# A Mamba scan whose decays lie in PSUM, with one bank each for the B and C rows and 5 of 16 products by C on GpSimd

## The chip, the cores and the metric

The program runs on one core of a Trainium2 chip. The metric is the device time of one execution in microseconds. In the text PE is TensorE, DVE is VectorE, ACT is ScalarE, POOL is GpSimd and SP is SyncE, as in the profile.

## The reference

Two transformer-like layers on x of 8 x 256 x 128, fp32, each with modulated layernorms. Layer 0 has a Mamba block and a mixture of experts, layer 1 has attention with 16 heads and a mixture of experts. The change touches the Mamba block:

```python
A = -jnp.exp(A_log)                                   # [256, 16]
delta_p = softplus(delta @ dt_proj_w + dt_proj_b) @ adj
deltaA = jnp.exp(jnp.einsum('bld,dn->bldn', delta_p, A))
dBu = jnp.einsum('bld,bln,bld->bldn', delta_p, Bmat, xi)
def step(h, inputs):
    dA_t, dBu_t, C_t = inputs
    h = dA_t * h + dBu_t
    return (h, jnp.einsum('bdn,bn->bd', h, C_t))
...
y = jnp.swapaxes(ys, 0, 1) + xi * D
y = y * silu(res)
return y @ out_proj_w                                 # then x = x + ga * y
```

There are 256 inner channels (two halves h of 128 partitions) and 16 states n. All eight sequences are scanned.

## The kernel before

The 2048 tokens are cut into four chunks c of 512 (two sequences). After the projections, `dlt` holds delta_p, `u` holds delta_p * xi and `bc` the rows of B and C. The scan stage then does 16 states in each chunk. One state takes, on five queues:

- PE: `b_row` (L1298) and `c_row` (L1302) spread one row of B or C over 128 partitions with a matmul into a PSUM bank, banks 0 and 1 by turns for B, 2 and 3 for C. `sum_state` (L1311) adds the products of both halves into banks 4 and 5 (fp32, so two matmuls make four records of the trace, as elsewhere on PE in fp32; with n = 0 the D term, L1310, comes first). `out_proj` (L1334) projects the gated result into bank 6.
- ACT: copies the B row to SBUF (`bsb`, L655), then computes the decays exp(A * delta) of both halves (`dA`, L659, 128 x 510 each) into one of four buffers. Two of these lie in `modrow[1]`, which is unused until later.
- POOL: `dBu` = u * B (L455), 128 x 1024, both inputs in SBUF. Two of the four buffers lie in `modrow[1]` too.
- DVE: the scan (L885, `tensor_tensor_scan`) over 1024 elements, with decays and `dBu` from SBUF, and the product by C (L893, `times_c`), which reads the scan's result from SBUF and the C row from PSUM.

The order is written out by hand. DVE runs scan n+1 before product n. PE runs in `state(n)`: B row n+4, C row n+1, sums n-2. The loop over the chunks starts at state 8 of one chunk and ends at state 7 of the next: `gated` (L907, times the gate, PSUM and SBUF inputs) follows state 1 of the next chunk, `out_proj` is done in two pieces after states 3 and 4, and `add_mamba` (L912 times ga, L917 added to x) follows state 7. Each queue waits on semaphores: `bbp`/`bsb` (B row made / copied), `cbp`/`hc` (C row made / product done), `dA`, `dBu`, `scan`, `hsum` (sums done), `yg`, `outp`, `x_a`. `CREDIT` is a constant offset which lets the first uses of a ring pass. `lent` is `modrow[1]`, `pb` are the eight PSUM banks. Rings have four buffers (`n % 4`) except the rows' two banks each.

After the stage come a layernorm, the router, the experts, the attention and the second experts.

## Time and profile before

| | us |
|---|---|
| median of 3 runs | 851.38 (849.89 to 852.84) |
| the profiled execution | 854.07 |
| its span in the trace | 852.3 |
| first scan's start to last product's end | 101.05 to 388.28 |

| engine | busy over the span | busy from 101 to 389 us (288 us) |
|---|---|---|
| PE | 544.2 (64%) | 187.58 |
| DVE | 596.0 (70%) | 286.78 |
| ACT | 340.3 (40%) | 117.18 |
| POOL | 443.6 (52%) | 258.12 |

The scan stage takes a third of the program. There, DVE and POOL are busy nearly throughout. A busy engine is one with an instruction under way; whether this works or is held up is to be seen only by comparing durations of the same instruction.

### The profile page before, as it was taken

To read this page: it belongs to the slowest core of one execution; us is meant where nothing else is said; L and a number is where in the kernel's file an instruction comes from. 1 tells how busy PE (TensorE), PEld (TensorE's weight loads), DVE (VectorE), ACT (ScalarE), POOL (GpSimd) and SP (SyncE) were. 2 spreads that over 40 slices of the span, in tenths; PEclk is the share of its full clock that TensorE was granted. 3 is DMA by queue.
4 is the path that set the end of the run, shared out by engine and by line. 5 is a ranking of instruction groups with operands and counts; after the bars stand their busy time and mean duration, and the time that the engine had idled before them with its cause. 6 is when DMAs were issued, how large, how long until landed. Compare 5 with 4: busy or idle time off the path is not lost.

```text
span 852.3 us, 8730 instructions
## 1 busy us (share of the span) xinstructions
PE 544.2 (64%) x2508; PEld 296.3 (35%) x2508; DVE 596.0 (70%) x799; ACT 340.3 (40%) x614; POOL 443.6 (52%) x254
## 2 busy tenths in 40 slices
PE   1797357666667667566636993553898885049950
PEld 1333022223223223223415882321444435028840
DVE  7898499999999999996961332865788827402322
ACT  0788443434344344320322441321677763114420
POOL 9008899999797797972479203750000005420015
PEclk9998677999898789887566997665999995559985
DMA  8200000000000000000131751398235000415713
GB/s 242 88 1 0 0 0 2 0 0 0 0 0 0 0 0 0 1 0 0 40 127 52 203 161 53 109 175 195 40 48 69 2 2 0 152 52 155 212 46 90
DMA packets 58003, 49.39 MB, mean 58 GB/s; under 512 B 6064, under 2 KB 52592, under 8 KB 57968
## 3 DMA queue, kind: packets, MB, share of 16 engines
q1 hardware_dynamic: 47760, 40.83, 19.3%
q0 software_dynamic: 2048, 4.20, 1.6%
q10 hardware_dynamic: 8160, 3.93, 1.6%
q8 instruction: 17, 0.28, 0.1%
q14 instruction: 18, 0.15, 0.1%
HBM read 31.51 MB, written 17.30 MB: 57 GB/s over the span
## 4 chain that ended last, share of the span: by engine, by line
DVE 37%; PE 28%; issue 14%; POOL 9%; DMA 4%; ACT 4%; SPq 2%; DVEq 1%; POOLq 0%; ACTq 0%
DVE scr L885 10%; DVE hT L885 9%; PE pb L1387 7%; PE pb L1395 6%; POOL xs L486 3%; PE pb L1492 3%; DVE xn L808 3%; PE pb L1478 3%; DVE big L834 2%; POOL big L496 2%; PE pb L1311 2%; DVE big L814 2%; DVE stats L796 1%; ACT scr L759 1%; PE pb L1378 1%
## 5 line engine op out<-in xcount | busy, mean ns | idle before, releaser
L455 POOL TENSOR_TENSOR modrow<-big,scr 128x1024 f32<-128x1024 f32 x32 | 129.9, 4075 | 20.8 <-ACT scr L655 20.8
L455 POOL TENSOR_TENSOR scr<-big,scr 128x1024 f32<-128x1024 f32 x32 | 121.8, 3821 | 9.3 <-DVE scr L885 7.0
L885 DVE TENSOR_TENSOR_SCAN scr<-dA,scr 128x1024 f32<-128x1024 f32 x32 | 108.1, 3381 | 4.2 <-POOL scr L455 4.2
L885 DVE TENSOR_TENSOR_SCAN hT<-modrow 128x1024 f32<-128x1024 f32 x32 | 104.2, 3256 | 0.0
L496 POOL DMA_INDIRECT big<-ys,posi x32 | 31.0, 970 | 131.1 <-DMA ys<-big 122.0
L679 ACT ACTIVATE scr<-pb,big 128x256 f32<-128x256 f32 x120 | 50.2, 471 | 119.0 <-PE pb L1387 118.5
L655 ACT ACTIVATE scr<-pb 128x512 f32<-128x512 f32 x64 | 38.2, 596 | 145.0 <-PE pb L1298 145.0
L1141 DVE TENSOR_REDUCE mx<-pb 128x4 f32<-128x1024 f32 x64 | 77.0, 1216 | 24.3 <-PE pb L1461 23.2
L1302 PE MATMUL pb<-bc,pick 128*128 (+1 forms) x64 | 27.7, 432 | 96.4 <-DVE scr L893 62.1
L759 ACT ACTIVATE scr<-pb 128x512 f32<-128x512 f32 x128 | 71.2, 591 | 36.7 <-PE pb L1478 35.3
L1311 PE MATMUL pb<-scr,ident 128*128 128x512 f32 x128 | 73.3, 699 | 0.0
L1311 PE MATMUL pb<-xn,ident 128*128 128x512 f32 x128 | 71.5, 689 | 0.0
L1387 PE MATMUL pb<-scr,big 128*128 128x256 f32 x240 | 64.3, 416 | 2.6 <-DVE scr L1032 1.4
L1395 PE MATMUL pb<-scr,big 128*128 128x256 f32 x240 | 57.2, 382 | 0.9 <-DVE scr L1037 0.9
L1302 PEld LDWEIGHTS pb<-bc,pick 128*128 128x128 bf16 x64 | 6.2, 98 | 146.0 <-DVE scr L893 89.5
L516 POOL COPY big<-scr 128x128 f32<-128x128 f32 x16 | 4.3, 297 | 98.8 <-PE pb L1492 98.8
L1478 PE MATMUL pb<-big 53*128 53x256 bf16 x256 | 44.6, 282 | 12.9 <-DMA big<-mparts 9.8
L1231 PE MATMUL pb<-ident,xn 128*128 128x128 f32 x64 | 18.8, 417 | 52.6 <-DVE xn L808 31.5
L1387 PEld LDWEIGHTS pb<-scr,big 128*128 128x128 f32 x240 | 47.7, 209 | 10.5 <-DVE scr L1032 2.2
L659 ACT ACTIVATE dA<-big,aneg 128x510 f32 x64 | 42.5, 712 | 14.5 <-DVE scr L885 14.5
L1461 PE MATMUL pb<-big 51*128 51x256 bf16 x256 | 38.3, 301 | 12.3 <-DMA big<-qk_parts 4.2
L1395 PEld LDWEIGHTS pb<-scr,big 128*128 128x128 f32 x240 | 43.9, 192 | 6.1 <-issue 1.3
(205 smaller groups left out, 1077.6 us busy)
## 6 DMA issues: line engine op xcount, KB each, us to landing
big<-in_blob SPq DMA_DIRECT2D x30, 515.5 KB, 3.8
big<-qk_parts SPq DMA_DIRECT2D x32, 192.0 KB, 5.4
xs<-big SPq DMA_DIRECT2D x4, 960.0 KB, 8.8
big<-xs SPq DMA_DIRECT2D x30, 128.0 KB, 3.6
ys<-big ACTq DMA_DIRECT2D x30, 128.0 KB, 3.6
qk_parts<-scr SPq DMA_DIRECT2D x8, 384.0 KB, 7.6
...
```

What stands on the lines that cost most here:

```text
L455: nc.gpsimd.tensor_tensor(dBu[n % 4], u[:, :, ts(c, CH)], bsb[n % 4].unsqueeze(1).to_broadcast([P, 2, CH]), ALU.mult).then_inc(s("dBu"), 1)
L496: nc.gpsimd.indirect_dma_start(out=yall[:, t * P:(t + 1) * P], out_offset=None, in_=ys_d[k], in_offset=bass.IndirectOffsetOnAxis(ap=posi[: ...
L659: nc.scalar.activation(dA[n % 4][:, h, :, 1:L], dlt[:, h, ts(c, CH)].rearrange("p (b l) -> p b l", b=2)[:, :, 1:L], ACT.Exp, scale=aneg[:, ...
L679: nc.scalar.activation(h1[m][:, f, :], pb[1 + f // 2][:, (f % 2) * ET:(f % 2 + 1) * ET], func, bias=blob[m][:, O_B1 + f:O_B1 + f + 1]).the ...
L759: nc.scalar.activation(pexp[h % 8], pb[4 + h % 2][:, :], ACT.Exp).then_inc(s("pT"), 1)
L885: V.tensor_tensor_scan(hs[n % 4].rearrange("p h t -> p (h t)"), dA[n % 4][:, :, :, :].rearrange("p h b l -> p (h b l)"), dBu[n % 4].rearra ...
L1141: V.tensor_reduce(mx[:, half, :, place, :], pairs[n % 2][:, :, :].rearrange("p k (q l) -> p k q l", q=2), AX.X, ALU.max, negate=True).then ...
L1311: mm(pb[4 + h][:, :], ident[:, :], hc[n % 4][:, h, :], start=False, stop=(n == NS - 1)).then_inc(s("hsum"), 1)
L1387: last = mm(pb[1 + g][:, f * ET:(f + 1) * ET], blob[m][:, (2 * g + f) * P:(2 * g + f + 1) * P], xtT[m], start=True, stop=True)
L1395: last = mm(pb[3][:, 0:ET], blob[m][:, O_W2 + f * P:O_W2 + (f + 1) * P], h1[m][:, f, :], start=(f == 0), stop=(f == FC - 1))
L1461: last = mm(pairs[n % 2][:, par, q * L:(q + 1) * L], qA[m][rows, j, q * P:(q + 1) * P], kA[m][rows, j, :], start=True, stop=True)
L1478: last = mm(pb[4 + h % 2][:, k * L:(k + 1) * L], kA[m][rows, h // 2, k * P:(k + 1) * P], qA[m][rows, h // 2, :], start=True, stop=True)
```

## The change

- The decays are written by ACT into PSUM: `dA[0]` is banks 0 and 1, `dA[1]` is banks 2 and 3. There are two buffers where there were four, so the decays of state n wait for scan n-2 (before: scan n-4). The first column of each sequence, always zero, is set by DVE (two memsets, `dA_edge`) in place of four memsets on POOL.
- B rows have bank 6 alone, C rows bank 7 alone. The output projection uses bank 6 as well, in one piece ahead of state 4 (`OUT_AT`) of the next chunk; `add_mamba` moves from behind state 7 to behind state 4, and B row 8 waits for it (`x_a`).
- ACT copies the B row of state n+2 behind the decays of state n (before: of state n ahead of them).
- For n in 0, 3, 6, 9, 12 (`POOLC`) the product by C is made by POOL. ACT copies the C row to SBUF for it (`csb`, two buffers in `modrow[1]`, where decays were), and POOL multiplies behind `dBu` n+3 (`hcp`). `both` counts how many of the products before q are on each engine.
- Some semaphores of the expert stages are shared by both layers (`t_xTp` and others, left out below). Their order and waits stay.

```diff
@@ -21,7 +21,9 @@
 EPS = 1e-5
 CREDIT = 8
 GT = 4
+POOLC = (0,3,6,9,12,)
 LEAD = 4
+OUT_AT = 4
 HEAD = 8
 QSCALE = float(np.float32(1.0) / np.sqrt(np.float32(HD)))
...
 
+def both(q):
+
+    whole, n = divmod(q, NS)
+    pool = whole * len(POOLC) + sum(k < n for k in POOLC)
+    return q - pool, pool
+
+
...
+
+        pairs = [ctx.enter_context(nc.psum_tensor(f"pb{k}", [P, 2, CH], fp32)) for k in range(4)]
+        pb = [pairs[k // 2][:, k % 2, :] for k in range(8)]
 
...
 
-        dA = [sb(f"dA{k}", [P, 2, 2, L])[:, :, :, :] for k in (0, 1)] + [
-            lent[:, k * 2 * CH:(k + 1) * 2 * CH].rearrange("p (h b l) -> p h b l", h=2, b=2) for k in (0, 1)]
+        dA = [pairs[k][:, :, :].rearrange("p h (b l) -> p h b l", b=2) for k in (0, 1)]
+        csb = [lent[:, k * CH:(k + 1) * CH] for k in (0, 1)]
         tmp = sb("tmp", [P, CH])
         big = sb("big", [P, 8 * T])
         scr = sb("scr", [P, 19, CH])
...
+
+        DC, PC = both(NS)
+
+        def wait_hc(eng, c, q):
+
+            if q % NS in POOLC:
+                eng.wait_ge(s("hcp"), c * PC + (both(q)[1] + 1 + CREDIT))
+            else:
+                eng.wait_ge(s("hc"), c * DC + (both(q)[0] + 1 + CREDIT))
 
         block = ctx.enter_context(nc.Block())
...
                 for h in range(2):
                     nc.gpsimd.memset(xraw[k][h][:, :, 0:PAD], 0.0).then_inc(s("consts"), 1)
             nc.gpsimd.memset(big[:, 6 * T:6 * T + MT * P], 0.0).then_inc(s("zeroed"), 1)
-            for k in range(4):
-                nc.gpsimd.memset(dA[k][:, :, :, 0:1], 0.0).then_inc(s("late_consts"), 1)
-
...
@@ -447,6 +462,14 @@
 
 
             pool.wait_ge(s("u"), NC)
+            def pool_c(c, n):
+                pool.wait_ge(s("csb"), c * PC + (both(n)[1] + 1 + CREDIT))
+                pool.wait_ge(s("scan"), c * NS + (n + 1 + CREDIT))
+                pool.wait_ge(s("hsum"), c * 2 * NS + (2 * n - 6 + CREDIT))
+                apart(pool)
+                nc.gpsimd.tensor_tensor(hc[n % 4], hs[n % 4], csb[both(n)[1] % 2].unsqueeze(1).to_broadcast([P, 2, CH]),
+                                        ALU.mult).then_inc(s("hcp"), 1)
+
             with pool.Fori(0, NC) as c:
                 for n in range(NS):
                     pool.wait_ge(s("bsb"), c * NS + (n + 1 + CREDIT))
@@ -454,6 +477,8 @@
                     apart(pool)
                     nc.gpsimd.tensor_tensor(dBu[n % 4], u[:, :, ts(c, CH)], bsb[n % 4].unsqueeze(1).to_broadcast([P, 2, CH]),
                                             ALU.mult).then_inc(s("dBu"), 1)
+                    if n - 3 in POOLC:
+                        pool_c(c, n - 3)
 
 
...
@@ -648,17 +673,38 @@
             act.wait_ge(s("aneg"), 1)
             act.wait_ge(s("gates"), 1)
             act.wait_ge(s("dlt"), 2 * NC)
-            with act.Fori(0, NC) as c:
+            act.wait_ge(s("dA_edge"), 1)
+
+            def b_copy(c, n):
+                act.wait_ge(s("bbp"), c * NS + (n + 1))
+                act.wait_ge(s("dBu"), c * NS + (n - 3 + CREDIT))
+                nc.scalar.activation(bsb[n % 4], pb[6][:, :], ACT.Copy).then_inc(s("bsb"), 1)
+
+            def c_copy(c, n):
+                i = both(n)[1]
+                act.wait_ge(s("cbp"), c * NS + (n + 1))
+                act.wait_ge(s("hcp"), c * PC + (max(i - 1, 0) + CREDIT))
+                nc.scalar.activation(csb[i % 2], pb[7][:, :], ACT.Copy).then_inc(s("csb"), 1)
+
+            def decay(c, n, last_chunk=False):
+                act.wait_ge(s("scan"), c * NS + (n - 1 + CREDIT))
+                for h in range(2):
+                    apart(act)
+                    nc.scalar.activation(
+                        dA[n % 2][:, h, :, 1:L], dlt[:, h, ts(c, CH)].rearrange("p (b l) -> p b l", b=2)[:, :, 1:L],
+                        ACT.Exp, scale=aneg[:, h * NS + n:h * NS + n + 1]).then_inc(s("dA"), 1)
+                if n + 2 < NS or not last_chunk:
+                    b_copy(c, n + 2)
+                if n - 2 in POOLC:
+                    c_copy(c, n - 2)
+
+            for n in range(2):
+                b_copy(0, n)
+            with act.Fori(0, NC - 1) as c:
                 for n in range(NS):
-                    act.wait_ge(s("bbp"), c * NS + (n + 1))
-                    act.wait_ge(s("dBu"), c * NS + (n - 3 + CREDIT))
-                    nc.scalar.activation(bsb[n % 4], pb[n % 2][:, :], ACT.Copy).then_inc(s("bsb"), 1)
-                    for h in range(2):
-                        act.wait_ge(s("scan"), c * NS + (n - 3 + CREDIT))
-                        apart(act)
-                        nc.scalar.activation(
-                            dA[n % 4][:, h, :, 1:L], dlt[:, h, ts(c, CH)].rearrange("p (b l) -> p b l", b=2)[:, :, 1:L],
-                            ACT.Exp, scale=aneg[:, h * NS + n:h * NS + n + 1]).then_inc(s("dA"), 1)
+                    decay(c, n)
+            for n in range(NS):
+                decay(NC - 1, n, last_chunk=True)
 
             def router(k):
 
...
 
+            for k in range(2):
+                last = V.memset(dA[k][:, :, :, 0:1], 0.0)
+            last.then_inc(s("dA_edge"), 1)
             dve.wait_ge(s("gates"), 1)
 
...
@@ -879,10 +928,10 @@
 
             def scan(c, d, n):
                 done = NS * d + n
-                dve.wait_ge(s("hc"), c * NS + (done - 3 + CREDIT))
+                wait_hc(dve, c, done - 4)
                 dve.wait_ge(s("dA"), c * 2 * NS + (2 * done + 2))
                 dve.wait_ge(s("dBu"), c * NS + (done + 1 + CREDIT))
-                V.tensor_tensor_scan(hs[n % 4].rearrange("p h t -> p (h t)"), dA[n % 4][:, :, :, :].rearrange("p h b l -> p (h b l)"),
+                V.tensor_tensor_scan(hs[n % 4].rearrange("p h t -> p (h t)"), dA[n % 2][:, :, :, :].rearrange("p h b l -> p (h b l)"),
                                      dBu[n % 4].rearrange("p h t -> p (h t)"), 0.0, ALU.mult, ALU.add).then_inc(s("scan"), 1)
 
             def times_c(c, d, n):
@@ -890,7 +939,7 @@
                 dve.wait_ge(s("cbp"), c * NS + (done + 1))
                 dve.wait_ge(s("hsum"), c * 2 * NS + (2 * done - 6 + CREDIT))
                 dve.wait_ge(s("scan"), c * NS + (done + 1 + CREDIT))
-                V.tensor_tensor(hc[n % 4], hs[n % 4], pb[2 + n % 2][:, :].unsqueeze(1).to_broadcast([P, 2, CH]), ALU.mult
+                V.tensor_tensor(hc[n % 4], hs[n % 4], pb[7][:, :].unsqueeze(1).to_broadcast([P, 2, CH]), ALU.mult
                                 ).then_inc(s("hc"), 1)
 
             def state(c, d, n, last_chunk=False):
@@ -898,7 +947,8 @@
                     scan(c, d, n + 1)
                 elif not last_chunk:
                     scan(c, d + 1, 0)
-                times_c(c, d, n)
+                if n not in POOLC:
+                    times_c(c, d, n)
 
             def gated(c, h):
 
@@ -933,7 +983,8 @@
                     if n == 1:
                         gated(c, 0)
                         gated(c, 1)
-                add_mamba(c)
+                    if n == 4:
+                        add_mamba(c)
             own.end(NC - 1)
             for n in range(HEAD, NS):
                 state(NC - 1, 0, n, last_chunk=True)
...
@@ -1294,17 +1345,23 @@
                 return ds(c * CH + d * CH, CH)
 
             def b_row(c, d, n):
-                pe.wait_ge(s("bsb"), c * NS + (NS * d + n - 1 + CREDIT))
-                mm(pb[n % 2][:, :], pick[:, n, :], bc[:, chunk(c, d)], start=True, stop=True).then_inc(s("bbp"), 1)
+                pe.wait_ge(s("bsb"), c * NS + (NS * d + n + CREDIT))
+                if d and n == OUT_AT + LEAD:
+                    pe.wait_ge(s("x_a"), c + 1 + CREDIT)
+                mm(pb[6][:, :], pick[:, n, :], bc[:, chunk(c, d)], start=True, stop=True).then_inc(s("bbp"), 1)
 
             def c_row(c, d, n):
-                pe.wait_ge(s("hc"), c * NS + (NS * d + n - 1 + CREDIT))
-                mm(pb[2 + n % 2][:, :], pick[:, NS + n, :], bc[:, chunk(c, d)], start=True, stop=True).then_inc(s("cbp"), 1)
+                q = NS * d + n - 1
+                if q % NS in POOLC:
+                    pe.wait_ge(s("csb"), c * PC + (both(q)[1] + 1 + CREDIT))
+                else:
+                    pe.wait_ge(s("hc"), c * DC + (both(q)[0] + 1 + CREDIT))
+                mm(pb[7][:, :], pick[:, NS + n, :], bc[:, chunk(c, d)], start=True, stop=True).then_inc(s("cbp"), 1)
 
             def sum_state(c, d, n):
                 if n == 0:
                     pe.wait_ge(s("yg"), c * 2 + 2 * d + CREDIT)
-                pe.wait_ge(s("hc"), c * NS + (NS * d + n + 1 + CREDIT))
+                wait_hc(pe, c, NS * d + n)
                 for h in range(2):
                     if n == 0:
                         mm(pb[4 + h][:, :], ddiag[:, h, :], xi[:, h, chunk(c, d)], start=True, stop=False)
@@ -1325,16 +1382,14 @@
                 elif d:
                     sum_state(c, 0, NS - 2 + n)
 
-            def out_proj(c, tiles):
-                if 0 in tiles:
-                    pe.wait_ge(s("yg"), c * 2 + 2 + CREDIT)
-                    pe.wait_ge(s("x_a"), c + CREDIT)
-                for q in tiles:
+            def out_proj(c, states):
+                pe.wait_ge(s("yg"), c * 2 + 2 + CREDIT)
+                pe.wait_ge(s("bsb"), c * NS + (states + CREDIT))
+                for q in range(CH // P):
                     for h in range(2):
                         last = mm(pb[6][:, q * P:(q + 1) * P], yg[h][:, q * P:(q + 1) * P], outw[:, h, :],
                                   start=(h == 0), stop=(h == 1))
-                if CH // P - 1 in tiles:
-                    last.then_inc(s("outp"), 1)
+                last.then_inc(s("outp"), 1)
 
             for n in range(LEAD):
                 b_row(0, 0, n)
@@ -1345,14 +1400,14 @@
                 for n in range(HEAD, NS):
                     state(c, 0, n)
                 for n in range(HEAD):
+                    if n == OUT_AT:
+                        out_proj(c, NS + OUT_AT + LEAD)
                     state(c, 1, n)
-                    if n in (3, 4):
-                        out_proj(c, (2 * n - 6, 2 * n - 5))
             for n in range(HEAD, NS):
                 state(NC - 1, 0, n, last_chunk=True)
             sum_state(NC - 1, 0, NS - 2)
             sum_state(NC - 1, 0, NS - 1)
-            out_proj(NC - 1, range(CH // P))
+            out_proj(NC - 1, NS)
 
             def router(k):
 
...
```

On POOL, inside the loop over the chunks (states 3 and 4 before, 3, product 0 and state 4 after; `modrow1` is here the buffer of `dBu` or `csb`, `scr` the other buffers of `dBu`, the scan's result or its product). Before:

```order
L453 REGISTER_ALU [waits bsb]
L455 TENSOR_TENSOR modrow1<-big,scr 128x1024 [waits scan]
L452 REGISTER_ALU
L455 TENSOR_TENSOR scr<-big,scr 128x1024 [waits bsb,scan]
L452 REGISTER_ALU
```

After:

```order
L476 REGISTER_ALU [waits bsb]
L478 TENSOR_TENSOR modrow1<-big,scr 128x1024 [waits scan]
L466 ISA
L468 ISA [waits scan,csb]
L470 TENSOR_TENSOR scr<-scr,modrow1 128x1024 [waits hsum]
L475 REGISTER_ALU
L478 TENSOR_TENSOR scr<-big,scr 128x1024 [waits bsb,scan]
```

The product by C of state 0 stands between `dBu` 3 and `dBu` 4, and its wait for `csb` and `scan` holds up `dBu` 4.

On DVE, around `add_mamba` at the chunk's end in the loop (`hT` and `scr` are the scan's results, `modrow1` and `scr` behind it `dBu`, `pb` the PSUM tensors of two banks each). Before, behind state 7:

```order
L885 SCALAR_TENSOR_TENSOR scr<-dA0,scr 128x1024 [waits dBu]
L893 TENSOR_TENSOR xn<-hT,pb1 128x1024 [waits scan,hsum,cbp]
L911 REGISTER_ALU
L912 ISA [waits outp]
L912 TENSOR_TENSOR tmp<-pb6,modrow0 128x512
L916 REGISTER_ALU
L917 ISA [waits dve_step]
L917 TENSOR_TENSOR x<-x,tmp 128x512
```

After, behind state 4:

```order
L934 SCALAR_TENSOR_TENSOR scr<-pb1,scr 128x1024 [waits dBu]
L942 TENSOR_TENSOR scr<-scr,pb3 128x1024 [waits scan,hsum,cbp]
L961 REGISTER_ALU
L962 ISA [waits outp]
L962 TENSOR_TENSOR tmp<-pb3,modrow0 128x512
L966 REGISTER_ALU
L967 ISA [waits dve_step]
L967 TENSOR_TENSOR x<-x,tmp 128x512
L270 REGISTER_ALU
L932 REGISTER_ALU [waits hc]
```

The scan reads `pb1` (decays) where it read `dA0` in SBUF, and the wait for `outp` now comes with three states of the loop's body still ahead.

## Rows read from the trace of the kernel before

**Rows 1.** The page's 40 slices, busy tenths: DVE, and TensorE's granted clock

```profile
DVE  7898499999999999996961332865788827402322
PEclk9998677999898789887566997665999995559985
```

**Rows 2.** Busy time by window

```profile
core 0: us, PE busy (x) PEld busy (x) DVE busy (x) ACT busy (x) POOL busy (x), PEclk, DMA share, GB/s
105.00:115.00 10.00, 1.03 (x2) 0.13 (x2) 9.97 (x6) 4.67 (x9) 10.00 (x3) 0.50 0.00 0
101.00:389.00 288.00, 187.58 (x434) 71.89 (x435) 286.78 (x140) 117.18 (x188) 258.12 (x71) 0.84 0.00 0
```

**Rows 3.** Instructions by line: duration ns min/median/max, first and last start

```profile
L885 DVE TENSOR_TENSOR_SCAN scr<-dA,scr x32: 2278/3268/4427, 101.0 to 375.8; 128x1024 f32<-128x1024 f32 x32
L455 POOL TENSOR_TENSOR scr<-big,scr x32: 2341/4336/4352, 98.6 to 362.7; 128x1024 f32<-128x1024 f32 x32
L893 DVE TENSOR_TENSOR scr<-scr,pb x32: 1185/1189/1222, 109.7 to 382.5; 128x1024 f32<-128x1024 f32 x32
L872 DVE TENSOR_TENSOR big<-big x4: 1211/1226/2051, 82.5 to 90.0; 128x1024 f32<-128x1024 f32 x4
L907 DVE TENSOR_TENSOR scr<-pb,big x8: 675/678/692, 183.8 to 393.4; 128x512 f32<-128x512 f32 x8
```

**Rows 4.** Timeline of DVE and POOL, 167 to 176 us (start, duration)

```profile
167.67 4.34 POOL L455 TENSOR_TENSOR scr<-big,scr 128x1024 f32<-128x1024 f32 x1
...
170.90 3.27 DVE L885 TENSOR_TENSOR_SCAN scr<-dA,scr 128x1024 f32<-128x1024 f32 x1
...
171.98 8.64 POOL L455 TENSOR_TENSOR modrow<-big,scr 128x1024 f32<-128x1024 f32 x2
...
174.09 1.19 DVE L893 TENSOR_TENSOR xn<-hT,pb 128x1024 f32<-128x1024 f32 x1
...
175.20 3.27 DVE L885 TENSOR_TENSOR_SCAN scr<-dA,scr 128x1024 f32<-128x1024 f32 x1
```

**Rows 5.** Timeline of DVE, 223 to 227 us, where POOL was waiting

```profile
223.66 2.28 DVE L885 TENSOR_TENSOR_SCAN hT<-modrow 128x1024 f32<-128x1024 f32 x1
225.87 1.19 DVE L893 TENSOR_TENSOR xn<-hT,pb 128x1024 f32<-128x1024 f32 x1
```

**Rows 6.** Timeline of PE and ACT, 175 to 184 us

```profile
175.34 0.39 PE L1302 MATMUL pb<-bc,pick 128*128 x1 [1.98 <-DVE xn L893]
...
175.56 1.88 PE L1311 MATMUL pb<-xn,ident 128*128 128x512 f32 x4
...
177.28 0.38 PE L1298 MATMUL pb<-bc,pick 128*128 x1
177.77 0.60 ACT L655 ACTIVATE scr<-pb 128x512 f32<-128x512 f32 x1 [2.15 <-PE pb L1298]
...
178.59 1.33 ACT L659 ACTIVATE dA<-big,aneg 128x510 f32 x2 [0.22 <-DVE scr L885]
...
179.87 3.28 PE L1311 MATMUL pb<-xn,ident 128*128 128x512 f32 x4
...
182.94 0.63 PE L1298 MATMUL pb<-bc,pick 128*128 x1
```

**Rows 7.** Timeline: `add_mamba` and the next scan on DVE, last projection on PE

```profile
211.94 0.68 DVE L912 TENSOR_TENSOR tmp<-pb,modrow 128x512 f32<-128x512 f32 x1
212.76 0.85 DVE L917 TENSOR_TENSOR x<-x,tmp 128x512 f32 x1
213.53 4.43 DVE L885 TENSOR_TENSOR_SCAN scr<-dA,scr 128x1024 f32<-128x1024 f32 x1
...
394.15 2.05 PE L1334 MATMUL pb<-outw,scr 128*128 128x128 f32 x16 [0.85 <-DVE scr L907]
```

**Rows 8.** Timeline of DVE: the first two scans and the last two products

```profile
101.05 8.61 DVE L885 TENSOR_TENSOR_SCAN scr<-dA,scr 128x1024 f32<-128x1024 f32 x2 [4.24 <-POOL scr L455]
...
385.96 2.32 DVE L893 TENSOR_TENSOR xn<-hT,pb 128x1024 f32<-128x1024 f32 x2
```

More of the change, by code:

```diff
@@ L153, in build @@
         rden = sb("rden", [P, 4 * QUADS, 2])
-        pairs = [ctx.enter_context(nc.psum_tensor(f"pb{k}", [P, 2, CH], fp32)) for k in range(2)]
-        pb = [pairs[k // 2][:, k % 2, :] for k in range(4)] + [
-            ctx.enter_context(nc.psum_tensor(f"pb{k}", [P, CH], fp32)) for k in range(4, 8)]
         xs_d = [dram(f"xs{k}", (MT * ET, D)) for k in (0, 1)]
@@ L233, in build @@
         ALL_W = 16 * len(W_LOADS)
-        CONSTS, LATE_CONSTS = 7, 9
+        CONSTS, LATE_CONSTS = 7, 5
         CREDITED = {
-            "Activation": "ys_out0 ys_out1 ys_out2 ys_out3 ys_out4 ln2_hT bsb ln0_hT f0_h2T f1_h2T f0_h1 f1_h1",
+            "Activation": "ys_out0 ys_out1 ys_out2 ys_out3 ys_out4 ln2_hT bsb csb ln0_hT f0_h2T f1_h2T f0_h1 f1_h1",
             "DVE": "scan hc yg x_a f0_ys f1_ys f0_ytT f1_ytT",
             "PE": "hsum outp f0_yp f1_yp",
-            "Pool": "dBu",
+            "Pool": "dBu hcp",
         }
@@ L1027, in rows_T @@
                     dve.wait_ge(s(f"tile_in{m}"), i * 32 + (32 + 32 * k * (MT // NB)))
-                    dve.wait_ge(s(f"f{k}_xTp"), t + 1)
+                    dve.wait_ge(s("t_xTp"), t + (k * MT + 1))
                     if k:
-                        V.tensor_copy(xtT[m], pb[0][:, 0:ET]).then_inc(s(f"f{k}_xtT"), 1)
+                        V.tensor_copy(xtT[m], pb[0][:, 0:ET]).then_inc(s("t_xtT"), 1)
                     else:
                         V.tensor_scalar(xtT[m], pb[0][:, 0:ET], blob[m][:, O_GB:O_GB + 1], blob[m][:, O_GB + 1:O_GB + 2],
-                                        ALU.mult, ALU.add).then_inc(s(f"f{k}_xtT"), 1)
+                                        ALU.mult, ALU.add).then_inc(s("t_xtT"), 1)
                 def plus_b2(t, m):
@@ L1040, in rows_out @@
                 def rows_out(t, m, stored):
-                    dve.wait_ge(s(f"f{k}_yb"), t + 1)
+                    dve.wait_ge(s("t_yb"), t + (k * MT + 1))
                     if stored is not None:
@@ L1378, in turn @@
                         last = nc.tensor.transpose(pb[0][:, q * P:(q + 1) * P], xt[m][:, q * P:(q + 1) * P], ident[:, :])
-                    last.then_inc(s(f"f{k}_xTp"), 1)
+                    last.then_inc(s("t_xTp"), 1)
                 def up(i, m):
                     t = i * NB + m
-                    pe.wait_ge(s(f"f{k}_xtT"), t + 1)
+                    pe.wait_ge(s("t_xtT"), t + (k * MT + 1))
                     for g in range(2):
@@ L1388, in up @@
                                       start=True, stop=True)
-                        last.then_inc(s(f"f{k}_hid"), 1)
+                        last.then_inc(s("t_hid"), 1)
                 def down_(t, m):
@@ L1403, in back @@
                         last = nc.tensor.transpose(pb[4][:, q * P:(q + 1) * P], ytT[m][:, q * P:(q + 1) * P], ident[:, :])
-                    last.then_inc(s(f"f{k}_yb"), 1)
+                    last.then_inc(s("t_yb"), 1)
                 for m in range(NB):
                     if m:
-                        pe.wait_ge(s(f"f{k}_xtT"), m)
+                        pe.wait_ge(s("t_xtT"), k * MT + m)
                     turn(0, m)
@@ L1417, in experts @@
                     for m in range(NB):
-                        pe.wait_ge(s(f"f{k}_xtT"), i * NB + m)
+                        pe.wait_ge(s("t_xtT"), i * NB + (k * MT + m))
                         turn(i, m)
```

2 lines of the change are left out of this document (1 added, 1 removed).

## The prediction

> **What bounds the kernel now.** Read the slices first [rows 1]: from slice 4 to 17 VectorE (DVE) is at 9 tenths, and this stage, the Mamba scan, is a third of the program. The window 101 to 389 us [rows 2] says the same with numbers: DVE busy 286.8 of 288 us, GpSimd (POOL) 258.1, TensorE (PE) 187.6, ScalarE (ACT) 117.2, granted clock 0.84. So two engines are full. Then ask if they are full of work. The durations by line [rows 3] say no: the scan takes 2278 ns at least and 3268 at the median for the same shape, POOL's multiplication by B 2341 and 4336. Something stretches both, and the multiplication by C, which takes 1185 to 1222 every time, is spared. The timeline shows what [rows 4]. POOL's row starts at 171.98, when the POOL row before it ends (167.67 + 4.34 = 172.01). The scan has its start at 170.90, but ends at 174.17, 2.16 us after 172.01. The POOL row then ends 2.1 us after 174.17. The two take turns of 2.15 us, each shut out while the other works, and a state costs the sum, 4.30 us (170.90 to 175.20), 64 times = 275 of the 287.2 us between the first scan's start, 101.05, and the last product's end, 388.28 [rows 8]. The multiplication by C, with one input in PSUM, runs at full speed inside POOL's turn.
>
> The Trainium skill, "SBUF — State Buffer", § Who interferes with whom, says that DVE with two SBUF inputs and a GpSimd instruction that reads SBUF exclude each other, and that with at most one SBUF input DVE does not contend. By that rule the trace agrees: turns of 2.15 us for the scan, none for the multiplication by C.
>
> **Decays in PSUM.** The scan now reads its decays from PSUM and only dBu from SBUF, the kind of operands that the C and gating products have. The gate product reads PSUM first and SBUF second, as the changed scan does, and 8 of them take 675 to 692 ns [rows 3]: no turns there either. So I take the scan at its speed when POOL is out: start to start 2.21 us (223.66 to 225.87, [rows 5]). The bounds are this and today's 3.2 us. A scan with a PSUM input isn't in the trace. The nearest pair is the product from PSUM, 1.19 us, against the product of two SBUF tensors, 1.21 to 1.23 without contention [rows 3]: PSUM costs nothing, so I stay at the lower bound. A rule speaks against it: "Perfetto Trace Analysis", § Optimizing Scalar/DVE Operations, of the Trainium skill gives DVE about 65 ns more access overhead on PSUM than on SBUF. By that the 64 scans would cost an estimated 4 us more; by the rows, nothing.
>
> **Five of 16 products by C on POOL.** DVE keeps 11 per chunk, start to start 1.11 us (174.09 to 175.20, [rows 4]). POOL gets 16 + 5 = 21 operations per chunk at 2.34 alone: 49.1 us. DVE has 16 x 2.21 + 11 x 1.11 = 47.6 us plus the chunk's end. They are balanced. In each group of three states (one product moved) POOL needs 4 x 2.33 = 9.3 and DVE 3 x 2.21 + 2 x 1.11 = 8.85. POOL falls behind by 0.45 us per group, has about one group's slack (below), and catches up in the four states from n = 12 to the next 0 and at the chunk's end. I charge 5 us in all (bounds 0 and 20 x 0.45 = 9).
>
> **One bank for B rows, one for C rows.** Both rings lose a bank, and ACT now copies B two states ahead, behind the decays. The longest chain, measured from the end of the product by C of state n-1 (t = 0, in [rows 6] that is 174.09 + 1.19 = 175.28): C row n at 0.06, the sums behind it at 0.28, B row n+4 at 2.0 to 2.38, ACT's copy of B at 2.49 to 3.09, its copy of C (moved states only) to 3.65, then POOL's product by C and, queued behind it, dBu n+4: 3.7 + 2 x 2.34 = 8.4. DVE wants dBu n+4 after three more scans and two products, at 8.85. So 0.45 us is left: hidden, but barely. Decays: ACT's pair of 1.33 us may start when scan n-2 is done, one scan and one product (3.3 us) before it is needed, unless ACT sits waiting for B row n+3: free at 3.09 or 3.65, done at 5.0, while scan n+3 starts at 5.5. Also covered by 0.5. ACT's work per state is 1.33 + 0.60 + 5/16 x 0.60 = 2.1 of 3.2 us. ACT writing PSUM instead of SBUF isn't shown; between the 0.60 of a copy out of PSUM and 0.71 it changes nothing on this path.
>
> That cover is gone when TensorE's clock is low. At full clock the four sum rows take 1.88 us, at the lower level (1.2 GHz) 3.28 [rows 6], and with the rows of B and C the chain is some 1.9 us longer, that is 1.9 - 0.45 = 1.45 us late. The clock of 0.84 over the stage [rows 2] is 32% of the time at the lower level (0.68 x 1 + 0.32 x 0.5). If that share of the 64 states runs their sums low, 20.5 x 1.45 = 30 us. But PE's work of about 2.3 us per state (175.34 to 177.66) then stands in 3.2 us, not in 4.3; the low stretch of the trace, 105 to 115 at 0.50, is one with 1.03 us of PE work in 10 [rows 2]. I expect fewer spells and take 9 us (bounds 0 and 30).
>
> **The projection in the B bank, add_mamba at state 4.** The output projection (8 fp32 matmuls, 16 records, 2.05 us [rows 7]) moves behind the sums of state 3 in one piece, and B row 8 of the next chunk may not be written before add_mamba has read the bank. In the time of the chain: C row 4 at 3.7, sums to 5.4, projection to 7.4. DVE reaches add_mamba at 2 scans + 1 product = 5.5 and waits 1.9. Its first half takes 0.68 [rows 7], to 8.1. Its second half adds two SBUF tensors and must take turns with POOL: POOL has dBu 7 from about 6.0 to 8.3, so the addition ends near 9.0. Together 3.5 us, where 211.94 to 213.53 = 1.6 stood before [rows 7] (bounds 1.6 and 5). Behind the wait stand, on PE, B row 8, C row 5 and sums; on ACT, the copy of B 8 (to 10.2) and the decays of state 7 behind it (to 11.5, wanted after scan 6 and product 5, at 12.3); on POOL, dBu 8 (10.2 to 12.5, wanted at 14.5). DVE has scan 6 in hand, so nothing more comes of it. Three boundaries: 10.5 us. The two gate products, 1.3 us, stay.
>
> Costed at nothing: four small memsets that leave POOL's preamble and two that DVE gets before the stage (DVE waits there for POOL's gates anyway), the merged semaphores of the expert stages, the tail after the last product (its sums, gating and projection stay).
>
> **The sum**, first scan to last product: 64 x 2.21 = 141.4, 44 x 1.11 = 48.8, gates 3.9, add_mamba 10.5, POOL 5, clock 9: 218.6 us, against 287.2. That is 68.6 us less. The profiled execution took 854.07 (span 852.3); it would be 785.5. It stood 2.7 above the median of 851.38, so I predict 851.4 - 68.6 = 783 us. With the last two terms at zero it is 769, with the clock's at 30 it is 804.
>
> **Rivals.** (B) The row chain over TensorE becomes the bound, more than in my 9 us. For it: slack of 0.45 us, single banks, four engines in a ring. Against it: PE has 0.9 us of spare time per state at full clock. Were the clock low throughout, PE would need 3.28 for the sums and 0.63 for each row, less some 0.3 of overlap, 4.2 us per state [rows 6], 64 times = 269, and with gates and add_mamba 283: 847 us. Half of the time low gives the middle, about 251 us and 815.
> (C) The port is not freed: the scan still takes its turn, because dBu, its second input, stays in SBUF. Then each product moved to POOL adds a turn that it did not need on DVE: 37 turns of 2.15 per chunk instead of 32, 5 x 2.15 x 4 = 43 us more, 894 us, slower. It decides as soon as the scan and POOL exclude each other at all. Against it stands the gate product with its second input in SBUF. The Trainium skill, "Perfetto Trace Analysis", § Optimizing Scalar/DVE Operations, warns that moving work between these two engines might not help as they share a port; for the moved products that is this rival.
> (D) The scan doesn't get faster, since reading PSUM costs it what the turns did (3.27 in place of 2.28): 64 x 1.0 = 64 us back, about 846 to 850, no gain to speak of. Against it: the product from PSUM is as fast as its twin from SBUF [rows 3].
>
> **Chances.** Forecast 0.68 (own range 767 to 804), B 0.20 (804 to 847), C 0.06, D 0.06. The range of 766 to 812 holds the forecast's and the nearer half of B. Faster by over 0.3% (what a measurement of this kernel can tell from no change): 0.68 + 0.20 + about half of D = 0.91. Within: 0.02. Slower: C and what is left of D, 0.07.
>
> **What would show it.** Scan rows of 2.2 to 2.4 us throughout, and POOL rows of 2.34 with scans beside them: the port. Rows of 3.3 and 4.3: C. Scan rows of 3.3 beside POOL rows of 2.3: D. States of about 3.1 us on average; idle time of DVE before the scan laid to ACT's decays or POOL's dBu beyond 20 us in the stage, with PE's sums at 1.06 us each: B. At each chunk's end an idle of about 2 us before the first half of add_mamba, a second half of 0.7 to 3 us, as POOL's turn falls. Wrong would be the forecast if the stage were over 240 us long, or if a stage after it changed by more than 5 us.

## The result, and the profile after

| | before | after |
|---|---|---|
| median of 4 runs, us | 852.11 (849.89 to 854.21) | 793.70 (789.59 to 796.12) |
| profiled execution, us | 854.07 | 789.59 |
| its span | 852.3 | 787.8 |
| first scan's start to last product's end | 287.2 | 228.1 (100.23 to 328.32) |
| granted clock from there to there | 0.84 | 0.94 |

The ratio is 0.931, with an interval of 0.926 to 0.936: 58.4 us less, where 68.6 were forecast and 783 us predicted. The range of 766 to 812 holds it. In the traces the scan stage gives 59.1 of the 64.5 us between the spans. The profiled execution of after is the fastest of its four runs, so it is the stage that is compared from here on, and it accounts for the medians by itself. The rest of the program took 565.1 us in the trace before and 559.7 after. In the variants below, whose edits touch the scan stage alone, it takes 561 to 569 us, so no gain outside the stage can be told from the spread.

First the turns of scan and POOL. Durations by line of the changed kernel (ns, minimum, median, maximum), the lines that answer to [rows 3]:

```profile
L934 DVE TENSOR_TENSOR_SCAN scr<-pb,scr x32: 2260/2282/2292, 100.2 to 317.6; 128x1024 f32<-128x1024 f32 x32
L478 POOL TENSOR_TENSOR scr<-big,scr x32: 2337/2354/2393, 97.8 to 315.1; 128x1024 f32<-128x1024 f32 x32
L470 POOL TENSOR_TENSOR scr<-scr,modrow x12: 2352/2362/2398, 107.0 to 322.0; 128x1024 f32<-128x1024 f32 x12
L942 DVE TENSOR_TENSOR scr<-scr,pb x20: 1191/1194/1222, 107.0 to 322.1; 128x1024 f32<-128x1024 f32 x20
L693 ACT ACTIVATE pb<-big,aneg x128: 671/684/695, 98.6 to 320.6; 128x510 f32 x96, 128x510 f32<-128x510 f32 x32
```

The scan's median was 3268 and POOL's 4336; now the minimum, the median and the maximum of each lie within 3%, at what each takes alone. The turns are gone altogether.

Then where DVE stands. Its waits in the stage (released by; us in total, times, longest):

```profile
DVE scr L942 <- PE pb L1359: 12.6, 4, 3.4
DVE tmp L962 <- PE pb L1390: 7.2, 3, 2.4
DVE scr L934 <- POOL scr L478: 5.7, 7, 4.3
DVE scr L957 <- PE pb L1368: 5.0, 4, 1.6
```

One of the waits for POOL, 4.3 us, is that of the first scan and lies before the stage. The other six are of 0.2 us. The rest comes four times or three times: once per chunk. By window (busy us and count of PE, its weight loads PEld, DVE, ACT, POOL; then the granted clock):

```profile
105.00:115.00 10.00, 5.45 (x9) 1.96 (x10) 9.77 (x6) 4.95 (x8) 10.00 (x5) 0.50 0.00 0
...
145.00:155.00 10.00, 6.97 (x18) 2.62 (x18) 9.75 (x7) 6.70 (x12) 10.00 (x6) 1.00 0.00 0
155.00:165.00 10.00, 6.74 (x17) 2.70 (x18) 8.22 (x7) 5.63 (x10) 9.71 (x5) 1.00 0.00 0
165.00:175.00 10.00, 6.40 (x12) 2.62 (x13) 6.82 (x5) 2.94 (x6) 3.77 (x3) 0.83 0.00 0
```

Inside a chunk DVE is busy 9.8 of 10 us and the clock is at its upper level. At the chunk's start DVE is down to 6.8, POOL to 3.8, and the clock is low for a third of the window. The timeline shows that place (start, duration, idle before and its releaser):

```profile
159.70 1.19 DVE L942 TENSOR_TENSOR scr<-scr,pb 128x1024 f32<-128x1024 f32 x1
...
161.11 0.38 PE L1359 MATMUL pb<-bc,pick 128*128 x1
...
161.33 1.88 PE L1368 MATMUL pb<-xn,ident 128*128 128x512 f32 x4
...
162.52 0.69 DVE L957 TENSOR_TENSOR scr<-pb,big 128x512 f32<-128x512 f32 x1 [1.63 <-PE pb L1368]
...
163.37 0.69 DVE L957 TENSOR_TENSOR scr<-pb,big 128x512 f32<-128x512 f32 x1 [0.16 <-PE pb L1368]
...
167.29 4.46 DVE L934 TENSOR_TENSOR_SCAN scr<-pb,scr 128x1024 f32<-128x1024 f32 x2
167.43 0.39 PE L1359 MATMUL pb<-bc,pick 128*128 x1 [4.00 <-DVE xn L942]
167.71 1.93 PE L1367 MATMUL pb<-big,ddiag 128*128 x2
169.43 1.92 PE L1368 MATMUL pb<-scr,ident 128*128 128x512 f32 x2
171.14 1.11 PE L1367 MATMUL pb<-big,ddiag 128*128 x2
172.08 1.02 PE L1368 MATMUL pb<-scr,ident 128*128 128x512 f32 x2
172.94 0.38 PE L1351 MATMUL pb<-bc,pick 128*128 x1
173.35 0.60 ACT L681 ACTIVATE scr<-pb 128x512 f32<-128x512 f32 x1 [5.68 <-PE pb L1351]
173.85 0.59 ACT L687 ACTIVATE modrow<-pb 128x512 f32<-128x512 f32 x1
...
174.50 0.39 PE L1359 MATMUL pb<-bc,pick 128*128 x1 [1.18 <-ACT modrow L687]
174.70 2.36 POOL L470 TENSOR_TENSOR xn<-hT,modrow 128x1024 f32<-128x1024 f32 x1 [6.23 <-ACT modrow L687]
...
174.92 1.22 DVE L942 TENSOR_TENSOR scr<-scr,pb 128x1024 f32<-128x1024 f32 x1 [3.18 <-PE pb L1359]
176.44 1.95 PE L1390 MATMUL pb<-outw,scr 128*128 128x128 f32 x16
...
178.54 0.69 DVE L962 TENSOR_TENSOR tmp<-pb,modrow 128x512 f32<-128x512 f32 x1 [2.40 <-PE pb L1390]
```

PE waits 4.0 us for the product of state 2, then makes C row 3, and then the first sums of the new chunk. These hold the D term as well (L1367): eight records, 5.2 us from 167.71 to 172.94, where the sums of an ordinary state take 1.9. The first of them run at the lower clock, after the wait: the same eight records of the kernel before, at the upper level, took 3.5 us, from 185.22 to 188.75:

```profile
185.22 1.12 PE L1310 MATMUL pb<-big,ddiag 128*128 x2 [0.88 <-DVE scr L907]
...
188.75 0.38 PE L1298 MATMUL pb<-bc,pick 128*128 x1
```

So of the 3.3 us that these sums take more than ordinary ones, about 1.6 are the D term's matmuls and 1.7 the clock. Everything that follows in the chain is late: B row 7, its copy, the copy of C row 3, C row 4, and DVE's product 4 behind it. It is the prediction's longest chain with 3.3 us more in one link.

The wait at the gates comes before all this. With one bank for the C rows, C row 2 is made only when product 1 is done (159.70 + 1.19 = 160.89), and the last sums of the old chunk, which the gates need, stand behind it on PE. The kernel before had no such wait inside the stage.

### The profile page after: what moved, and what is told of

It is laid out like the page before. It is cut to its first block, busy times and chain, and to the rows that moved or that the text cites. A ratio compares the mean times of both kernels' runs of the same rounds, so it can differ in the third digit from the quotient of the medians.

```text
span 787.8 us, 8952 instructions
## 1 busy us (share of the span) xinstructions
PE 515.0 (65%) x2498; PEld 289.0 (37%) x2508; DVE 510.5 (65%) x781; ACT 345.6 (44%) x634; POOL 380.7 (48%) x270
## 4 chain that ended last, share of the span: by engine, by line
PE 43%; DVE 22%; issue 11%; POOL 8%; ACT 7%; DMA 4%; SPq 2%; another core or an unknown queue 1%; POOLq 0%; DVEq 0%; ACTq 0%
PE pb L1368 8%; PE pb L1442 7%; PE pb L1450 7%; POOL xs L511 4%; PE pb L1547 3%; DVE xn L854 3%; PE pb L1533 3%; DVE big L880 2%; PE pb L1336 2%; POOL big L521 2%; DVE xn L942 2%; DVE big L860 2%; PE pb L1359 2%; ACT pb L693 1%; PE pb L1367 1%
## 5 line engine op out<-in xcount | busy, mean ns | idle before, releaser
L693 ACT ACTIVATE pb<-big,aneg 128x510 f32 (+1 forms) x128 | 82.9, 685 | 9.7 <-DVE hT L934 8.0
L478 POOL TENSOR_TENSOR scr<-big,scr 128x1024 f32<-128x1024 f32 x32 | 74.8, 2357 | 8.3 <-ACT scr L681 8.3
L934 DVE TENSOR_TENSOR_SCAN scr<-pb,scr 128x1024 f32<-128x1024 f32 x32 | 72.7, 2281 | 5.9 <-POOL scr L478 5.7
L478 POOL TENSOR_TENSOR modrow<-big,scr 128x1024 f32<-128x1024 f32 x32 | 74.9, 2361 | 0.0
L934 DVE TENSOR_TENSOR_SCAN hT<-pb,modrow 128x1024 f32<-128x1024 f32 x32 | 72.7, 2280 | 0.3
L1368 PE MATMUL pb<-scr,ident 128*128 128x512 f32 x128 | 63.7, 618 | 0.0
L1359 PE MATMUL pb<-bc,pick 128*128 (+1 forms) x61 | 24.9, 407 | 58.1 <-DVE xn L942 25.9
L1442 PE MATMUL pb<-scr,big 128*128 128x256 f32 x240 | 60.4, 397 | 3.0 <-DVE scr L1081 1.6
L1368 PE MATMUL pb<-xn,ident 128*128 128x512 f32 x128 | 60.0, 592 | 3.3 <-DVE scr L942 3.3
L1450 PE MATMUL pb<-scr,big 128*128 128x256 f32 x240 | 56.9, 380 | 0.9 <-DVE scr L1088 0.9
L1433 PE MATMUL pb<-ident,big 128*128 128x128 f32 x60 | 12.3, 288 | 46.4 <-DMA big<-xs 46.4
```

The source lines that it names most:

```text
L478: nc.gpsimd.tensor_tensor(dBu[n % 4], u[:, :, ts(c, CH)], bsb[n % 4].unsqueeze(1).to_broadcast([P, 2, CH]), ALU.mult).then_inc(s("dBu"), 1)
L693: nc.scalar.activation(dA[n % 2][:, h, :, 1:L], dlt[:, h, ts(c, CH)].rearrange("p (b l) -> p b l", b=2)[:, :, 1:L], ACT.Exp, scale=aneg[:, ...
L934: V.tensor_tensor_scan(hs[n % 4].rearrange("p h t -> p (h t)"), dA[n % 2][:, :, :, :].rearrange("p h b l -> p (h b l)"), dBu[n % 4].rearra ...
L1359: mm(pb[7][:, :], pick[:, NS + n, :], bc[:, chunk(c, d)], start=True, stop=True).then_inc(s("cbp"), 1)
L1368: mm(pb[4 + h][:, :], ident[:, :], hc[n % 4][:, h, :], start=False, stop=(n == NS - 1)).then_inc(s("hsum"), 1)
L1442: last = mm(pb[1 + g][:, f * ET:(f + 1) * ET], blob[m][:, (2 * g + f) * P:(2 * g + f + 1) * P], xtT[m], start=True, stop=True)
```

## The experiments

All are edits of the changed kernel. Times are medians of four or five runs, the ratio is to the kernel before as it ran beside them (851.97 to 853.53 us). The changed kernel itself ran in another batch; the medians of the kernel before differ by at most 1.6 us between batches. "Stage" is from the first scan's start to the last product's end, in the profiled execution. Theory 1: the end of the turns (the freed port) gives most of the gain, and the moved products give what they take off DVE. Theory 2: the shortfall of 10 us is the D term's place in the chain at the chunk's start. Theory 3 came later.

| kernel | time, us | ratio, 95% interval | stage, us |
|---|---|---|---|
| changed kernel | 793.70 | 0.926 to 0.936 | 228.1 |
| no products on POOL | 804.56 | 0.938 to 0.947 | 238.7 |
| decays in SBUF | 892.19 | 1.039 to 1.049 | 328.3 |
| D term early | 779.86 | 0.909 to 0.918 | 214.5 |
| projection one state later | 789.39 | 0.921 to 0.930 | 224.1 |
| no D term | 785.52 | 0.919 to 0.924 | 221.8 |
| D term early, projection later | 776.20 | 0.907 to 0.912 | 211.6 |
| D term early, no products on POOL | 794.60 | 0.932 to 0.935 | 228.7 |
| C copied first | 784.59 | 0.916 to 0.925 | 219.7 |
| all three | 773.35 | 0.904 to 0.913 | 209.5 |

**No products on POOL.**

```diff
-POOLC = (0,3,6,9,12,)
+POOLC = ()
```

> The changed kernel with all 64 products by C on VectorE (POOLC empty, no copies of C rows), decays still in PSUM. Theory 1 (the freed port gives most of the gain, the moved products give what they take off VectorE): 20 products of 1.11 us come back, 22 us, less some 5 to 10 us of waits at the chunk starts that hang on the copy of the C row: stage 235 to 245 us in place of 228, total 803 to 814. Rival (the chain of rows over TensorE and ScalarE bounds the stage, the products were free anyway): stage 225 to 231, total 790 to 797.

Measured: 804.56 us, stage 238.7. This is theory 1, with a little more lost than the 5 to 10 us that it allowed: in the stage the moved products are worth 10.6 us of 22.2. The decays in PSUM, the row banks and the moved projection give 48.9 us of this batch's 853.44, and the 20 products give the last 10.9. What each of those three gives by itself is not shown. The products take 22 us of work off DVE, so half of their worth is lost somewhere.

**Decays in SBUF.**

```diff
-        dA = [pairs[k][:, :, :].rearrange("p h (b l) -> p h b l", b=2) for k in (0, 1)]
+        dA = [sb(f"dA{k}", [P, 2, 2, L])[:, :, :, :] for k in (0, 1)]
```

> The changed kernel with its two decay buffers in SBUF, everything else as changed. Theory 1 (scan and GpSimd exclude each other when both scan inputs are in SBUF): 84 GpSimd operations and 64 scans take turns of 2.15 us, 318 us, plus ends and waits: stage 320 to 335, total 884 to 900, slower than the kernel before; scan rows of 3.3 us and GpSimd rows of 4.3. Rival (the gain came from the moved products, the order and the rings, and the place of the decays matters little): total under 815, scan rows of 2.3.

Measured: 892.19 us, stage 328.3, slower than before by 4.4%. Its durations by line:

```profile
L934 DVE TENSOR_TENSOR_SCAN scr<-dA,scr x32: 2258/4320/4428, 101.1 to 413.7; 128x1024 f32<-128x1024 f32 x32
```

and its timeline:

```profile
176.88 6.64 POOL L478 TENSOR_TENSOR scr<-big,scr 128x1024 f32<-128x1024 f32 x2
178.99 1.19 DVE L942 TENSOR_TENSOR xn<-hT,pb 128x1024 f32<-128x1024 f32 x1
...
181.25 4.42 DVE L934 TENSOR_TENSOR_SCAN scr<-dA,scr 128x1024 f32<-128x1024 f32 x1 [1.07 <-POOL scr L478]
183.47 8.65 POOL L478 TENSOR_TENSOR modrow<-big,scr 128x1024 f32<-128x1024 f32 x2
...
185.59 1.19 DVE L942 TENSOR_TENSOR xn<-hT,pb 128x1024 f32<-128x1024 f32 x1
```

The scan that starts at 181.25 waits until POOL is done (176.88 + 6.64 = 183.5) and works to 185.67, 2.2 us. The POOL row behind it is held up for as long. There are 64 + 84 = 148 turns of 2.15 us, 318 of the 328. This was the price of rival C, within 2 us, so with everything else of the change in place, the place of one operand of the scan decides between 892 and 794. The scan's median was expected at 3.3 us and is 4.3: half of the scans or more start as a turn of POOL begins, like the one at 181.25, and wait out the whole turn. That the kernel is 39 us slower than before fits the 20 operations more on POOL (20 x 2.15 = 43), but no run has the decays in SBUF and no products moved, so this part is argued, not shown. With the decays in PSUM the same 20 products were worth 11 us.

**D term early.** TensorE issues the D term's matmuls in state 2, ahead of C row 3, as soon as the gates have read the banks:

```diff
+            def d_term(c, d):
+                pe.wait_ge(s("yg"), c * 2 + 2 * d + CREDIT)
+                for h in range(2):
+                    mm(pb[4 + h][:, :], ddiag[:, h, :], xi[:, h, chunk(c, d)], start=True, stop=False)
...
+                if n == 2:
+                    d_term(c, d)
                 if n + 1 < NS:
                     c_row(c, d, n + 1)
...
-                if n == 0:
-                    pe.wait_ge(s("yg"), c * 2 + 2 * d + CREDIT)
                 wait_hc(pe, c, NS * d + n)
                 for h in range(2):
-                    if n == 0:
-                        mm(pb[4 + h][:, :], ddiag[:, h, :], xi[:, h, chunk(c, d)], start=True, stop=False)
```

> The changed kernel with the D term's matmuls (L1367) issued ahead of C row 3 in state 2 of each chunk, where TensorE sat idle for 4 us, instead of behind it inside the first sums. Theory 2 (the 10 us that the prediction missed are the D term's matmuls in the chain from C row 3 over B row 7 and the copy of C to C row 4 and the product behind it): VectorE's 12.6 us of waiting for the C row at four chunk starts falls below 4, and TensorE's clock does not drop there: stage 215 to 221, total 780 to 786. Rival (the wait is set by the gating and the projection around it, or by the low clock alone, so it turns up as a longer wait for the projection): total 790 to 796, the wait for the projection grows from 7.2 to 14 us or more.

Measured: 779.86 us, stage 214.5, 13.6 us less than the changed kernel: theory 2, a little below its ranges. The same place in its timeline:

```profile
161.96 1.98 PE L1364 MATMUL pb<-big,ddiag 128*128 x4 [0.77 <-DVE scr L957]
...
165.19 0.39 PE L1359 MATMUL pb<-bc,pick 128*128 x1 [1.25 <-DVE xn L942]
165.42 1.88 PE L1369 MATMUL pb<-scr,ident 128*128 128x512 f32 x4
...
169.43 1.20 DVE L942 TENSOR_TENSOR scr<-scr,pb 128x1024 f32<-128x1024 f32 x1
170.63 1.95 PE L1393 MATMUL pb<-outw,scr 128*128 128x128 f32 x16
...
172.74 0.69 DVE L962 TENSOR_TENSOR tmp<-pb,modrow 128x512 f32<-128x512 f32 x1 [2.11 <-PE pb L1393]
```

The D term now lies in PE's idle time, the sums take 1.88, product 4 doesn't wait (over all chunks DVE waits 0.3 us for the C row instead of 12.6), and the wait for the projection has not grown (2.11 after 2.40), which was the rival's sign. The wait at the gates stays as it was, 1.63 and 0.16 us.

**No D term.** To part the length of those matmuls from the clock behind the wait:

```diff
-                    if n == 0:
-                        mm(pb[4 + h][:, :], ddiag[:, h, :], xi[:, h, chunk(c, d)], start=True, stop=False)
-                    mm(pb[4 + h][:, :], ident[:, :], hc[n % 4][:, h, :], start=False, stop=(n == NS - 1)).then_inc(s("hsum"), 1)
+                    mm(pb[4 + h][:, :], ident[:, :], hc[n % 4][:, h, :], start=(n == 0), stop=(n == NS - 1)).then_inc(s("hsum"), 1)
```

> The changed kernel without the D term: its matmuls (L1367) are left out, so y lacks xi * D; TensorE still sits idle for 4 us ahead of C row 3 of each chunk. It separates two parts of the early D term's gain. If only the length of the D term's matmuls in the chain mattered (3.4 us or less per chunk start): VectorE's wait for C row 4 all but vanishes, total 777 to 782, as with the early D term. Rival (the low clock that follows the idle time matters too, and the early D term also kept TensorE busy there): the sums of state 0 still run at the lower level, 3.3 us in place of 1.9, VectorE waits 1 to 1.5 us at each chunk start, total 783 to 788.

Measured: 785.52 us, stage 221.8. Less work than with the early D term, and 5.7 us slower. Its timeline:

```profile
165.21 0.61 PE L1359 MATMUL pb<-bc,pick 128*128 x1 [4.22 <-DVE xn L942]
165.61 3.62 PE L1366 MATMUL pb<-scr,ident 128*128 128x512 f32 x4
...
171.26 1.22 DVE L942 TENSOR_TENSOR scr<-scr,pb 128x1024 f32<-128x1024 f32 x1 [1.73 <-PE pb L1359]
```

DVE's waits for C row 4 over the four chunks (us in total, times, longest):

```profile
DVE scr L942 <- PE pb L1359: 4.8, 4, 1.7
```

And the window from 160 to 176 us (granted clock behind POOL's count), for the changed kernel, the early D term and this one:

```profile
160.00:176.00 16.00, 10.77 (x23) 4.24 (x23) 11.04 (x8) 6.04 (x11) 9.77 (x5) 0.89 0.00 0
160.00:176.00 16.00, 11.07 (x40) 5.45 (x39) 13.31 (x10) 6.30 (x12) 11.37 (x6) 1.00 0.00 0
160.00:176.00 16.00, 9.33 (x30) 4.49 (x29) 11.29 (x9) 5.04 (x9) 10.91 (x5) 0.79 0.00 0
```

PE idles for 4.22 us and the sums then take 3.62 instead of 1.88 (3.12 and 2.63 in the next two chunks). DVE waits 1.73 us for C row 4 here, and 0.8 to 1.3 in the other chunks. So the clock is part of it: the early D term does two things, it shortens the chain and it fills the idle time before it. In the stage, leaving the matmuls out saves 6.3 us (228.1 to 221.8); placing them early saves 7.3 more. Of these, 6.9 are waits at product 4 and for the projection which the early D term has not, and that is what the low clock costs this kernel.

**Projection one state later.**

```diff
-OUT_AT = 4
+OUT_AT = 5
...
-                    if n == 4:
+                    if n == OUT_AT:
                         add_mamba(c)
```

> The changed kernel with projection and add_mamba behind state 5 instead of state 4 (OUT_AT 5). Theory 2: the projection then stands behind C row 5, which waits for VectorE's own product and not for ScalarE's copy of C row 3, so the wait for the projection falls from 2.4 to about 1 us per chunk, while the wait of 3.2 us at C row 4 stays: total 4 us less at most, 788 to 793. Rival (the projection's place costs nothing or its wait is only moved): within 1.5 us of the changed kernel.

Measured: 789.39 us, stage 224.1, 4.0 us less in the stage. The wait for the projection over all four chunks, of which 2.1 us is the program's last, is 5.8 us, so about 1.2 per boundary where it was 2.4. That of product 4 stays (11.4 us).

**Both.**

> The early D term and the projection behind state 5 together. Theory 2: the two waits are separate links, so their gains add: the wait for the projection of 2.1 us per chunk falls to about 1, total 3 to 4 us less than with the early D term alone, 775 to 778, the fastest. Rival (one hides the other): 779 to 781.

Measured: 776.20 us, stage 211.6, 3.0 us below the early D term alone in the stage. The gains add, less a little.

**D term early, no products on POOL.**

> The early D term with all 64 products by C on VectorE. Moving the 20 products was worth only 11 us with the D term in its place, of 22 that they take off VectorE. Theory 2 (the rest went into the waits at the chunk starts, which hang on the copy of the C row behind the D term): with the D term early the moved products are worth their full 20 x 1.11 = 22 us, so this kernel takes 799 to 803, 20 to 23 us more than with them on GpSimd. Rival (half of their worth is lost on GpSimd's pace and the copies all along the chunk): 789 to 795.

Measured: 794.60 us, stage 228.7. Here theory 2 missed: the time lies in the rival's range. The moved products are worth 14.2 us in the stage with the early D term (228.7 to 214.5), 10.6 without. The D term explains 3.6 of the 11.6 us that were missing, not all. The waits of DVE say where 6 of the other 8 went. With products on POOL it waits longer for the projection (8.5 against 4.5 us), for the gates' sums (10.1 against 9.4) and for dBu (5.6 against 4.3). Most of the rest is that DVE's busy time in the stage falls by 20.7 us (220.6 to 199.8) and not by 22.2.

**Theory 3.** A moved product makes the chain longer at every third state: C row n+1 must wait for the copy of C row n, and that stands behind the sums, B row n+4 and its copy. ACT could copy C first:

```diff
-                if n + 2 < NS or not last_chunk:
-                    b_copy(c, n + 2)
                 if n - 2 in POOLC:
                     c_copy(c, n - 2)
+                if n + 2 < NS or not last_chunk:
+                    b_copy(c, n + 2)
```

> The changed kernel with only the order of ScalarE's two copies exchanged: the C row ahead of the B row. Theory 3: at the chunk start C row 4 no longer hangs on the copies behind B row 7 but only on TensorE's order, 1.3 us sooner of 3.2, and GpSimd's product of state 0 of the next chunk follows sooner: stage 221 to 225 us in place of 228.1, total 786 to 790. Rival (the D term and the low clock alone set the wait): stage 227 to 229, total 792 to 795.

Measured, on the changed kernel: 784.59 us, stage 219.7, 8.4 us less and more than expected. Its timeline at the chunk's start:

```profile
166.91 0.60 ACT L687 ACTIVATE modrow<-pb 128x512 f32<-128x512 f32 x1 [0.39 <-PE pb L1359]
167.77 2.35 POOL L470 TENSOR_TENSOR xn<-hT,modrow 128x1024 f32<-128x1024 f32 x1 [1.31 <-ACT modrow L687]
...
171.53 0.38 PE L1359 MATMUL pb<-bc,pick 128*128 x1
...
171.95 1.22 DVE L942 TENSOR_TENSOR scr<-scr,pb 128x1024 f32<-128x1024 f32 x1 [1.36 <-PE pb L1359]
```

The copy follows its C row at once, during the D term. C row 4 comes straight behind B row 7, without the 1.2 us of PE idle before it, and product 4 waits 1.36 instead of 3.18. Part of this is that the clock rose sooner in this chunk, so that the first sums took 4.65 us instead of 5.23. Over the three boundaries product 4 waits 1.3 us less on average, which is what theory 3 gave. DVE's idle time in the stage is down by 7.1 us, 5.3 of them at product 4; the last 1.3 us are shorter busy time, for which there is no explanation here.

> Early D term, projection behind state 5, and ScalarE copies the C row ahead of the B row (one line moved), so that the copy of C follows C row n at once and not the sums, B row n+4 and its copy. Theory 3 (what the moved products still lost, 8 of 22 us, is the long chain from C row n to C row n+1 and to GpSimd's product): the copy is done some 2.5 us sooner, GpSimd's product and the C row behind it with it; the waits of VectorE for dBu (1.1 us) go and those for the projection halve: stage 205 to 209 us in place of 211.6, total 770 to 774. Rival (GpSimd and VectorE bound the stretches between the chunk ends by their work, and the rest is the projection's own length): stage 210.5 to 212, total 775 to 777.

Measured, with all three edits: 773.35 us, stage 209.5. The time is as expected, the stage half a microsecond above. DVE's waits for POOL's dBu, the first scan's left out, are down from 1.3 to 0.9 us, and were to vanish. Those for the projection went only from 5.0 to 4.5 us, not to half. So theory 3 fell in part: of the 8 us that the moved products still lost, the other order of the copies gives back 2.1 in the stage. Where the rest could be won is open. This is the fastest of all, 2.6% below the changed kernel and 9.2% below the one before.

## Why the prediction was right or wrong

- **Bound of the kernel before: right.** Two engines in turns of 2.15 us. The decays in SBUF bring the turns back, at 328 us for 148 of them.
- **Scan at 2.21 us from PSUM: right.** 2282 ns at the median, 2278 was the lone scan of [rows 3]. The Trainium skill, "Perfetto Trace Analysis", § Optimizing Scalar/DVE Operations, gives DVE about 60 ns of overhead on SBUF and about 125 on PSUM, an estimated 65 ns more for each scan. The trace does not agree for this instruction: the difference is 4 ns. By the Trainium skill, "SBUF — State Buffer", § Who interferes with whom, the scan with one SBUF input stays out of POOL's way; the trace agrees (2260 to 2292 beside POOL rows of 2.35).
- **DVE's own work: right.** Its terms of work (scans, products, gates, the two halves of add_mamba) come to about 198 us, 200.1 are in the trace. What missed is the idle time: 20 us in the sum (5 for POOL, 9 for the clock, 6.4 for the projection), 28.0 in the trace.
- **POOL, 5 us: the wrong wait.** DVE waited only 1.4 us for dBu in the stage. But the charge was all that the prediction took off the 22.2 us of the moved products, and they lost 11.6 (stage of 238.7 without them, 228.1 with them), most of it in the wait for C row 4 (12.6 us against 4.3 without moved products).
- **The clock, 9 us spread over the states: the wrong place.** I took the spells of low clock as something that hits a share of all states. Inside the chunks the clock stays at 1.00, where the stage before had 0.84. It is low only in the first 15 us and behind PE's 4 us of idle time at the chunk's start. There it has its price: 7.3 us in the kernel without the D term.
- **The chunk's end, the step that failed.** The prediction followed the chain there with the sums of an ordinary state (1.7 us) and found 1.9 us of waiting for the projection. Behind the projection it expected nothing more, and rightly; what it missed lies ahead of it. The first sums of a chunk hold the D term and take 5.2 us; [rows 6] show only an ordinary state, and I had named the D term's line in the kernel's description without giving it a price. At the boundary shown, DVE waited 1.8 us at the gates, 3.2 at product 4 and 2.4 for the projection. Over the three boundaries this is 21.4 us instead of 5.7, and another 3.4 in the first chunk. The early D term takes 12.3 of this back at product 4 and 0.9 at the projection.
- **The gates: put at nothing.** The two gate products were to stay at their 1.3 us of work. They wait 5.0 us in all, and the early D term changes nothing in this. That the single bank for C rows is the cause is read from the timeline; no run gives it a second bank.
- **add_mamba's own work: as forecast.** From its first half's start to the next scan's it took 1.44 us (178.54 to 179.98), where 1.6 were forecast. Its second half met no turn of POOL: POOL's row ended at 179.37 as it began (177.02 + 2.35), and the next waited for a copy of B until 181.34.
- **The number: near by luck.** The waits at the chunks' ends and starts cost 19 us more than the sum has for them. The charges for POOL and the clock, 14 us, came to 1.4 us where they were put. With these two put right alone, the forecast would have been about 770 us, and the 794 measured would be 23 away and not 11. The forecast is as near as it is because these two errors stand against each other.
- **Rivals.** C is dead, with its price confirmed. D is dead. B is half of the truth: the chain over PE did become the bound, but at four places of the program, not along it.
